# Ten gathers of a recommendation kernel's third part issued in two blocks, with two GpSimd additions between them, and the third part's turning and steps one or two groups later

## The chip, the cores and the metric

The kernel runs as one program on the eight cores of one Trainium2 chip. Cores 0 to 3 lie on one die, cores 4 to 7 on the other. Each core computes 64 of the 512 rows of the batch and never talks to another. The metric is the device time in microseconds of the slowest core, as the median of several runs.

## The reference

For each of 512 samples, 39 rows of 16 floats are fetched from 39 tables by index: `e` has the shape (512, 39, 16). Two layers of pairwise products follow, then a small network on their sums:

```
x1[b,s,d] = relu(sum over h,m of e[b,h,d]  * e[b,m,d] * W1[s,h,m] + b1[s])     s < 128
x2[b,s,d] = relu(sum over h,m of x1[b,h,d] * e[b,m,d] * W2[s,h,m] + b2[s])     s < 128
z = concat(x1.sum(d), x2.sum(d))                                               # 256
h = relu(concat(z, dense_ctx) @ W_top1 + b_top1)                               # 512
h = relu(h @ W_top2 + b_top2)                                                  # 256
y = h @ W_top3                                                                 # (512, 1)
```

In the second layer h runs over the 128 outputs of the first and m over the 39 fields, so W2 is 128 x (39 * 128).

## The kernel before, in words

**Tiling.** A core has 64 samples times 16 values of d, 1024 columns, in eight tiles of 128. The tiles are taken in four *pairs* (numbers 0 to 3). The 64 samples are cut into three *parts* (chunks 0, 1 and 2 in the code, `E = (16, 16, 32)`; the text calls them first, second and third): the first feeds pair 0, the second pair 1, the third pairs 2 and 3.

**Getting a part in.** GpSimd issues one indirect DMA for each column of indices (`emb<-in_tables,rows_sb`): five for each of the first two parts, ten for the third, FH[2] = 10. VectorE multiplies what has landed with masks (`set_apart`, tile `emb_apart`, two instructions). TensorE *turns* it (`turn`: 32 short steps, L564 in the profile) so that fields lie on partitions, ScalarE and VectorE split it in a high and a low half (`x_high_part`, `x_low_part`).

**Layer 1 of a part.** TensorE repeats the fields by a selection matrix (`repeat(c, i)`, L579), eight times; the first repeat is copied by ScalarE (`first_factor`), each of the other seven is multiplied with it by VectorE (`product(c, j)`, tile `prod`, L376), and TensorE multiplies the product with a slice of W1 (`layer1(c, j)`, L589). VectorE adds the bias and clips (`finish_x1`, L382), ScalarE rounds x1 to its high half (`x1_high_part`), VectorE makes the low half (`x1_low_part`, L387) and later the sum over d (`pool_x1`, L393). `scalars` and `copy_scalars` give the fields as per-partition scalars.

**Layer 2.** For each pair there are ten *groups* of four fields (the last of three), each with two *halves*, one for each tile of the pair: 80 banks in the order `L2_ORDER`. Group numbers in this text run through all pairs, 0 to 39: group 12 is the third of pair 1. TensorE fills a bank by three matmuls (high x high, high x low, low x high: L629, L630, L633). 41 banks are taken by VectorE, which multiplies each field's 128 columns with a scalar and adds them up (`add_bank`, L408). The other 39 are scaled by ScalarE (`scale_bank`, L525); the first such bank of each tile goes to `part` itself, and the 31 others go into a ring of six places, `scaled`, from which GpSimd adds them to `part` (L326). At the end of each of the first three pairs GpSimd folds `part` twice (L332, L335). VectorE joins both sums in `finish_x2` (L416, L427, L430), two to three groups into the next pair.

**W2 arrives in ten pieces** and is split in a high half (ScalarE) and a low half (VectorE, `w2_low_piece`, tile `w_low`, L349: 128 x 512 minus 128 x 512, both in SBUF). The first three low halves are made at the start, the other seven one in each of groups 0 to 6.

**What sets the order.** Each engine has its program written out by hand, and waits on semaphores. The steps of the second and third part lie between layer 2's groups: `layer1_behind(at)` is called on VectorE, ScalarE and TensorE behind group `at`, and compares it with four tables: `TURN_AT` (turning; `set_apart` one group earlier), `FIRST_AT` (repeat 0, the first factor, the scalars), `SECOND_AT` (the first product; one in each of seven groups) and `LAG` (how many groups the layer-1 matmul comes behind its product). `X1_AT` follows from them: the group behind which x1 is finished; p1 is summed two groups behind that. For the third part the values before are 6, 9, 10 and 1, so `X1_AT` is 17, and pair 2, which needs this x1, starts with group 20. The second part has its steps in groups 0 to 8 in both kernels. `X1_AT[LAST]` also decides from which group on the ring of PSUM banks of layer 2 has bank 2 as a sixth member (L245).

**The queues.** GpSimd's queue holds all 20 gathers ahead of all its additions: it waits for `x_turned` (first part turned) ahead of the second part's five and for `x1_ready` (first part's x1 done) ahead of the third part's ten. `gathered[LAST]` counts the landings of the ten. `set_apart(2)` on VectorE waits for it, and so does SyncE, ahead of six loads with the weights and inputs of the final layers, which TensorE uses behind group 39 (`mlp_start`).

Of the kernel before, what the change touches and what calls it, by code (L numbers as in the profile page):

```python
# [32 lines left out]
BANK = 512  # L33
# [4 lines left out]
CHUNKS = len(E)  # L38
LAST = CHUNKS - 1
MP = 40  # L40
F = [P // e for e in E]
FH = [MP // f for f in F]
EX = [slice(sum(E[:c]), sum(E[:c + 1])) for c in range(CHUNKS)]
ROWS = [sum(FH[:c]) for c in range(CHUNKS + 1)]
# [5 lines left out]
X_LOW = 64  # L50
# [4 lines left out]
WIDTH = [D * e for e in E]  # L55
# [6 lines left out]
SHIFTS = (M + 1) // 2 + 1  # L62
KG = P // M
L1_ROWS = KG * M
L1_TILES = SHIFTS // KG
# [27 lines left out]

TURN_AT = (None, -1, 6)
FIRST_AT = (None, 0, 9)
SECOND_AT = (None, 1, 10)
LAG = (None, 1, 1)
X1_AT = tuple(at if at is None else at + L1_TILES - 1 + lag for at, lag in zip(SECOND_AT, LAG))  # L100
WARM = (0, 0, 0)
# [3 lines left out]
def fields(g):  # L105
    return range(MG * g, min(MG * (g + 1), M))


def build(nc, args, out):
    (tables, ids, select, fold, w1_fwd, w1_bwd, b1, w2, b2, dense_t, wt1_z, wt1_d, wt2, bt2, ones,  # L110
     wt3) = args
    assert SHIFTS == KG * L1_TILES and max(WIDTH) == BANK and MP <= X_LOW

    with ExitStack() as ctx:
        def sb(name, shape, dt=F32):
            return ctx.enter_context(nc.sbuf_tensor(name, shape, dt))

        def sem(name):
            return ctx.enter_context(nc.semaphore(name))
# [22 lines left out]
        rows_sb = sb("rows_sb", [P, ROWS[-1]], I32)  # L142
        emb = sb("emb", [P, ROWS[-1], D])
# [43 lines left out]
        gathered = [sem(f"gathered{c}") for c in range(CHUNKS)]  # L187
# [6 lines left out]
        x_turned = sem("x_turned")  # L194
# [8 lines left out]
        x1_ready = sem("x1_ready")  # L203
# [31 lines left out]
        def pool_added(bank):  # L235

            return POOL_ORDER.index(bank) + 1
# [63 lines left out]
        @block.gpsimd  # L301
        def _(pool):

            pool.wait_ge(ids_in, 16)
            nc.gpsimd.tensor_tensor(rows_sb[:], ids_sb[:, 0, :], ids_sb[:, 1, :], ALU.add).then_inc(rows_ready, 1)
            pool.wait_ge(rows_ready, 1)
            for c in range(CHUNKS):
                if c == 1:
                    pool.wait_ge(x_turned, 1)
                if c == LAST:  # L310
                    pool.wait_ge(x1_ready, 1)
                for n in range(ROWS[c], ROWS[c + 1]):
                    nc.gpsimd.indirect_dma_start(  # L313
                        out=emb[:, n, :], out_offset=None, in_=tables,
                        in_offset=bass.IndirectOffsetOnAxis(ap=rows_sb[:, n:n + 1], axis=0)
                    ).then_inc(gathered[c], 16)


            for pair in range(PAIRS):
                for bank in [bank for bank in POOL_ORDER if bank[0] == pair]:  # L320
                    _, g, half = bank
                    t, n, width = 2 * pair + half, pool_added(bank), len(fields(g)) * S
                    pool.wait_ge(scaled_ready, act_scaled(bank))
                    if n > 1:
                        pool.wait_ge(part_added, n - 1)
                    nc.gpsimd.tensor_tensor(part[:, t, 0:width], part[:, t, 0:width],  # L326
                                            scaled[:, (n - 1) % SCALED_RING, 0:width], ALU.add).then_inc(part_added, 1)
                if pair == PAIRS - 1:
                    break
                tiles = slice(2 * pair, 2 * pair + 2)  # L330
                pool.wait_ge(part_added, pool_added(last_of(POOL_ORDER, pair)))
                nc.gpsimd.tensor_tensor(part[:, tiles, 0:2 * S], part[:, tiles, 0:2 * S], part[:, tiles, 2 * S:4 * S],  # L332
                                        ALU.add).then_inc(part_folded, 1)
                pool.wait_ge(part_folded, 2 * pair + 1)
                nc.gpsimd.tensor_tensor(part[:, tiles, 0:S], part[:, tiles, 0:S], part[:, tiles, S:2 * S],  # L335
                                        ALU.add).then_inc(part_folded, 1)

        @block.vector
        def _(dve):
# [92 lines left out]
            def layer1_behind(at):  # L432

                for c in range(1, CHUNKS):
                    if c > 1 and at == TURN_AT[c] - 1:
                        set_apart(c)
                    if c > 1 and at == TURN_AT[c]:
                        x_low_part(c)
                    if 0 <= at - SECOND_AT[c] < L1_TILES:
                        product(c, at - SECOND_AT[c])  # L440
                    if at == X1_AT[c]:
# [45 lines left out]
        def _(act):  # L487
# [40 lines left out]
            def layer1_behind(at):  # L528
                for c in range(1, CHUNKS):
                    if c > 1 and at == TURN_AT[c]:  # L530
                        x_high_part(c)
                    if at == FIRST_AT[c]:
                        first_factor(c)
# [22 lines left out]
        def _(pe):  # L556
# [103 lines left out]
            def layer1_behind(at):  # L660
                for c in range(1, CHUNKS):
                    if at == TURN_AT[c]:
                        turn(c)
                    if at == FIRST_AT[c]:
                        repeat(c, 0)
                        scalars(c)
                    j = at - SECOND_AT[c]
                    if 0 <= j - LAG[c] < L1_TILES:
# [134 lines left out]
```

## Time and profile before

| what | value |
|---|---|
| median of 3 runs | 130.93 us (130.57 to 131.79) |
| the profiled execution | 131.81 us |
| its slowest core, span | core 7, 129.7 us |
| other cores, span | 121.2 to 128.9 us |
| core 7: TensorE busy (matmul) | 100.0 us, 77% |
| core 7: VectorE busy | 82.9 us, 64% |
| core 7: GpSimd busy | 66.0 us, 51% |
| core 7: ScalarE busy | 53.9 us, 42% |

The profile is one execution; its span runs from the first to the last instruction of a core, and the time holds a little more than the longest span. A busy share is an average over stages with different limits, so it doesn't say which engine a stage waits for. That is read from the idle time of an engine and from what ended it. All positions in the text are microseconds from the start of the core's span; they belong to core 7 where no core is named. PE is TensorE, DVE VectorE, ACT ScalarE, POOL GpSimd, SP SyncE. Ends of matmuls are modelled.

### The profile page before, as it was taken

To read this page: it belongs to the slowest core of one execution; us is meant where nothing else is said; L and a number is where in the kernel's file an instruction comes from. 1 tells how busy PE (TensorE), PEld (TensorE's weight loads), DVE (VectorE), ACT (ScalarE), POOL (GpSimd) and SP (SyncE) were. 2 spreads that over 40 slices of the span, in tenths; PEclk is the share of its full clock that TensorE was granted. 3 is DMA by queue.
4 is the path that set the end of the run, shared out by engine and by line. 5 is a ranking of instruction groups with operands and counts; after the bars stand their busy time and mean duration, and the time that the engine had idled before them with its cause. 6 is when DMAs were issued, how large, how long until landed. Compare 5 with 4: busy or idle time off the path is not lost.

```text
span 129.7 us, 1619 instructions; the slowest of 8 cores (121.2 to 129.7 us)
## 1 busy us (share of the span) xinstructions
PE 100.0 (77%) x470; PEld 78.5 (61%) x470; DVE 82.9 (64%) x231; ACT 53.9 (42%) x176; POOL 66.0 (51%) x62
## 2 busy tenths in 40 slices
PE   0000168999527799799999999999859999996794
PEld 0000167887324577687755677788557878885792
DVE  2201914456063975958988774799997879999211
ACT  0312118415300633355737335588724688860000
POOL 0275027438782447405814473387947397883000
PEclk9999999999995559999999999999995999999655
DMA  3995499101010640000000000000000000000000
GB/s 100 179 236 139 128 208 230 13 0 13 5 8 5 217 122 0 0 3 5 0 0 0 0 0 0 0 5 0 5 0 0 0 0 3 0 0 0 0 0 0
DMA packets 4423, 5.26 MB, mean 41 GB/s; under 512 B 1564, under 2 KB 2652, under 8 KB 4415
## 3 DMA queue, kind: packets, MB, share of 16 engines
q1 hardware_dynamic: 3254, 3.73, 11.3%
q10 hardware_dynamic: 521, 1.28, 3.7%
q0 software_dynamic: 640, 0.17, 2.2%
q8 instruction: 3, 0.05, 0.2%
q14 instruction: 5, 0.04, 0.1%
HBM read 5.17 MB, written 0.00 MB: 40 GB/s over the span
## 4 chain that ended last, share of the span: by engine, by line
PE 56%; DVE 25%; issue 8%; DMA 8%; ACT 1%; ACTq 1%; another core or an unknown queue 0%; DVEq 0%
PE banks L589 11%; DVE acc L408 11%; PE banks L633 10%; PE banks L629 10%; PE banks L630 10%; DMA w_bwd_sb<-in_w_bwd 8%; PE banks L564 5%; PE banks L579 3%; PE banks L715 3%; DVE w_low L349 3%; DVE p L393 2%; DVE prod L376 2%; PE banks L707 2%; DVE x L427 1%; DVE x L416 1%
## 5 line engine op out<-in xcount | busy, mean ns | idle before, releaser
L326 POOL TENSOR_TENSOR part<-part,scaled 128x512 f32<-128x512 f32 (+1 forms) x31 | 39.7, 1281 | 31.4 <-ACT scaled L525 29.8
L525 ACT ACTIVATE scaled<-banks,x 128x128 f32<-128x128 f32 x121 | 33.8, 375 | 32.7 <-PE banks L633 32.7
L408 DVE SCALAR_TENSOR_TENSOR acc<-banks,x,acc 128x128 f32<-128x128 f32 x143 | 39.5, 340 | 8.4 <-PE banks L633 8.2
L629 PE MATMUL banks<-w_high,x_high 128*128 128x512 f32 (+1 forms) x80 | 34.0, 425 | 1.8 <-DVE acc L408 1.8
L633 PE MATMUL banks<-w_high,x_low 128*128 128x512 f32 (+1 forms) x80 | 33.0, 412 | 0.0
L630 PE MATMUL banks<-w_low,x_high 128*128 128x512 f32 (+1 forms) x80 | 32.9, 411 | 0.0
L313 POOL DMA_INDIRECT emb<-in_tables,rows_sb x20 | 19.5, 973 | 14.8 <-PE banks L564 6.5
L589 PE MATMUL banks<-prod,w_sb 117*128 117x256 f32 (+1 forms) x42 | 18.9, 542 | 7.2 <-issue 3.9
L629 PEld LDWEIGHTS banks<-w_high,x_high 128*128 128x128 f32 x80 | 16.2, 202 | 7.1 <-DVE acc L408 3.0
L564 PE MATMUL banks<-fold_sb,emb_apart 128*40 128x16 f32 (+1 forms) x96 | 7.2, 229 | 15.8 <-DVE emb_apart L358 15.8
L633 PEld LDWEIGHTS banks<-w_high,x_low 128*128 128x128 f32 x80 | 16.1, 202 | 3.9 <-DVE x_low L387 0.4
L630 PEld LDWEIGHTS banks<-w_low,x_high 128*128 128x128 f32 x80 | 16.0, 200 | 3.2 <-issue 0.2
L564 PEld LDWEIGHTS banks<-fold_sb,emb_apart 128*40 128x40 f32 x96 | 6.9, 163 | 16.4 <-issue 16.0
L589 PEld LDWEIGHTS banks<-prod,w_sb 117*128 117x128 f32 x42 | 8.4, 230 | 11.2 <-issue 5.6
L376 DVE TENSOR_TENSOR prod<-first,banks 117x256 f32<-117x256 f32 (+1 forms) x21 | 10.4, 504 | 7.0 <-issue 5.3
L579 PE MATMUL banks<-x_split,select_sb 104*117 104x256 f32 (+1 forms) x24 | 13.9, 602 | 1.1 <-DVE x_split L366 1.1
L525 ACT ACTIVATE part<-banks,x 128x128 f32<-128x128 f32 x32 | 8.8, 381 | 4.4 <-PE banks L633 4.4
L495 ACT CAST w_high<-w_raw 128x512 fp32r<-128x512 f32 (+1 forms) x10 | 5.8, 609 | 7.4 <-DMA w_raw<-in_w 6.6
L349 DVE TENSOR_TENSOR w_low<-w_raw,w_high 128x512 fp32r<-128x512 f32 (+1 forms) x10 | 8.0, 817 | 0.0
L579 PEld LDWEIGHTS banks<-x_split,select_sb 104*117 104x117 f32 x24 | 5.3, 235 | 3.6 <-issue 2.8
L408 DVE SCALAR_TENSOR_TENSOR acc<-banks,x,b_rep 128x128 f32<-128x128 f32 x8 | 2.8, 344 | 4.9 <-remote 3.9
L345 DVE TENSOR_TENSOR w_sb<-w_fwd_sb,w_bwd_sb 117x896 f32<-117x896 f32 x1 | 1.1, 1092 | 6.7 <-DMA w_bwd_sb<-in_w_bwd 6.7
(43 smaller groups left out, 63.5 us busy)
## 6 DMA issues: line engine op xcount, KB each, us to landing
w_raw<-in_w SPq DMA_DIRECT2D x9, 256.0 KB, 3.9
wt_z_sb<-in_wt_z SPq DMA_DIRECT2D x1, 512.0 KB
wt_sb<-in_wt SPq DMA_DIRECT2D x1, 512.0 KB
w_fwd_sb<-in_w_fwd ACTq DMA_DIRECT2D x1, 409.5 KB
w_bwd_sb<-in_w_bwd ACTq DMA_DIRECT2D x1, 409.5 KB
select_raw<-in_select ACTq DMA_DIRECT2D x1, 396.5 KB
emb<-in_tables,rows_sb POOLq DMA_INDIRECT x20
w_raw<-in_w SPq DMA_DIRECT2D x1, 192.0 KB
```

The source lines that it names most:

```text
L313: nc.gpsimd.indirect_dma_start(out=emb[:, n, :], out_offset=None, in_=tables, in_offset=bass.IndirectOffsetOnAxis(ap=rows_sb[:, n:n + 1], ...
L326: nc.gpsimd.tensor_tensor(part[:, t, 0:width], part[:, t, 0:width], scaled[:, (n - 1) % SCALED_RING, 0:width], ALU.add).then_inc(part_adde ...
L349: nc.vector.tensor_tensor(w2_low[:, pieces(n)], w2_raw[:, pieces(n)], w2_high[:, pieces(n)].bitcast(F32), ALU.subtract).then_inc(w2_low_re ...
L376: nc.vector.tensor_tensor(prod[:, n % PROD_RING, 0:WIDTH[c]], first[:, COLS[c]], factor, ALU.mult).then_inc(prod_ready, 1)
L408: nc.vector.scalar_tensor_tensor(acc[:, odd, t, :], src, scalar, b2_rep[:] if opens and k == 0 else acc[:, odd, t, :], ALU.mult, ALU.add). ...
L525: last = nc.scalar.mul(dst[:, k * S:(k + 1) * S], l2_dst(bank)[:, k * S:(k + 1) * S], x0[:, t, m:m + 1])
L564: last = nc.tensor.matmul(turned(c)[:, d * E[c]:(d + 1) * E[c]], emb_apart[:, c, :, d], fold_sb[:, FOLD[E[c]]], start=True, stop=True)
L579: nc.tensor.matmul(rep_bank_of(c, i), select_sb[:, i * L1_ROWS:(i + 1) * L1_ROWS], x_split[:, COLS[c]], start=True, stop=True).then_inc(re ...
L589: nc.tensor.matmul(x1_bank[:, 0:WIDTH[c]], w1_sb[:, j, :], prod[:, n % PROD_RING, 0:WIDTH[c]], start=(j == 0), stop=(j == L1_TILES - 1)).t ...
L629: nc.tensor.matmul(dst, x1_high[:, tile], w2_high[:, cols], start=True, stop=False)
L630: nc.tensor.matmul(dst, x1_high[:, tile], w2_low[:, cols], start=False, stop=False)
L633: nc.tensor.matmul(dst, x1_low[:, tile], w2_high[:, cols], start=False, stop=True).then_inc(l2_made, 1)
```

## The change

The ten gathers of the third part are issued in blocks given by a new table, `GATHERS = (5, 0, 5)`: five where all ten were, none behind GpSimd's first addition and five behind its second. The third part's turning moves from group 6 to 8 (and `set_apart` with it from 5 to 7), its first repeat, first factor and scalars from 9 to 10, its products from groups 10 to 16 to 11 to 17, its layer-1 matmuls from 11 to 17 to 12 to 18, its x1 from behind group 17 to behind group 18, and its p1 from 19 to 20. No instruction is added or taken away.

```diff
-TURN_AT = (None, -1, 6)
-FIRST_AT = (None, 0, 9)
-SECOND_AT = (None, 1, 10)
+GATHERS = (5, 0, 5)
+TURN_AT = (None, -1, 8)
+FIRST_AT = (None, 0, 10)
+SECOND_AT = (None, 1, 11)
...
-            for c in range(CHUNKS):
-                if c == 1:
-                    pool.wait_ge(x_turned, 1)
-                if c == LAST:
-                    pool.wait_ge(x1_ready, 1)
-                for n in range(ROWS[c], ROWS[c + 1]):
-                    nc.gpsimd.indirect_dma_start(
-                        out=emb[:, n, :], out_offset=None, in_=tables,
-                        in_offset=bass.IndirectOffsetOnAxis(ap=rows_sb[:, n:n + 1], axis=0)
-                    ).then_inc(gathered[c], 16)
+            def gather(c, n):
+                nc.gpsimd.indirect_dma_start(
+                    out=emb[:, n, :], out_offset=None, in_=tables,
+                    in_offset=bass.IndirectOffsetOnAxis(ap=rows_sb[:, n:n + 1], axis=0)
+                ).then_inc(gathered[c], 16)
+
+            for n in range(ROWS[0], ROWS[1]):
+                gather(0, n)
+            pool.wait_ge(x_turned, 1)
+            for n in range(ROWS[1], ROWS[2]):
+                gather(1, n)
+            pool.wait_ge(x1_ready, 1)
+            for n in range(ROWS[LAST], ROWS[LAST] + GATHERS[0]):
+                gather(LAST, n)
...
                     nc.gpsimd.tensor_tensor(part[:, t, 0:width], part[:, t, 0:width],
                                             scaled[:, (n - 1) % SCALED_RING, 0:width], ALU.add).then_inc(part_added, 1)
+                    if n < len(GATHERS):
+                        for k in range(sum(GATHERS[:n]), sum(GATHERS[:n + 1])):
+                            gather(LAST, ROWS[LAST] + k)
```

## Rows read from the trace of the kernel before

**Rows 1.** Cores view: span and mean granted clock, median of each die.
```profile
die 0 (median of its cores): 123.8 us, clock 0.935
...
die 1 (median of its cores): 128.9 us, clock 0.921
```

**Rows 2.** Core 7 stretches: length, each engine busy (count), clock, DMA share, GB/s.
```profile
52.70:63.50 10.80, 10.57 (x69) 8.67 (x70) 8.82 (x27) 5.17 (x17) 5.16 (x5) 1.00 0.01 2
...
63.50:84.30 20.80, 20.63 (x81) 14.32 (x80) 15.99 (x45) 10.34 (x37) 9.78 (x8) 1.00 0.00 0
...
84.30:95.30 11.00, 9.22 (x40) 7.11 (x38) 10.93 (x29) 7.64 (x29) 9.27 (x8) 1.00 0.01 3
...
95.30:113.60 18.30, 18.26 (x77) 14.99 (x78) 15.54 (x54) 12.29 (x45) 12.46 (x12) 0.91 0.00 0
```

**Rows 3.** GpSimd timeline, core 7: start us, us, engine, line, operation, [idle before].
```profile
31.38 1.40 POOL L313 DMA_INDIRECT emb<-in_tables,rows_sb  x1 [0.27 <-issue]
...
39.11 0.95 POOL L313 DMA_INDIRECT emb<-in_tables,rows_sb  x1 [0.27 <-issue]
...
43.70 2.95 POOL L326 TENSOR_TENSOR part<-part,scaled 128x512 f32<-128x512 f32 x2 [3.65 <-ACT scaled L525]
...
48.37 1.28 POOL L326 TENSOR_TENSOR part<-part,scaled 128x512 f32<-128x512 f32 x1 [1.71 <-ACT scaled L525]
...
53.22 1.47 POOL L326 TENSOR_TENSOR part<-part,scaled 128x512 f32<-128x512 f32 x1 [1.35 <-ACT scaled L525]
```

**Rows 4.** Timeline of ScalarE, core 7.
```profile
42.48 2.17 ACT L525 ACTIVATE scaled<-banks,x 128x128 f32<-128x128 f32 x8 [7.66 <-PE banks L633]
```

**Rows 5.** Timeline of VectorE, core 7, groups 1 to 6.
```profile
35.89 0.35 DVE L408 SCALAR_TENSOR_TENSOR acc<-banks,x,b_rep 128x128 f32<-128x128 f32 x1 [3.93 <-remote]
...
46.92 0.68 DVE L349 TENSOR_TENSOR w_low<-w_raw,w_high 128x512 fp32r<-128x512 f32 x1
...
51.11 1.31 DVE L349 TENSOR_TENSOR w_low<-w_raw,w_high 128x512 fp32r<-128x512 f32 x1
...
52.68 0.88 DVE L358 TENSOR_TENSOR emb_apart<-emb,fold_sb 128x320 f32<-128x320 f32 x2
...
54.52 0.59 DVE L349 TENSOR_TENSOR w_low<-w_raw,w_high 128x384 fp32r<-128x384 f32 x1
```

**Rows 6.** Timeline of TensorE, core 7, groups 6 to 10.
```profile
52.81 0.70 PE L589 MATMUL banks<-prod,w_sb 117*128 117x256 f32 x2 [0.84 <-DVE prod L376]
...
53.56 2.43 PE L564 MATMUL banks<-fold_sb,emb_apart 128*40 128x32 f32 x32
...
57.42 0.60 PE L589 MATMUL banks<-prod,w_sb 117*128 117x256 f32 x2
...
63.50 0.40 PE L579 MATMUL banks<-x_split,select_sb 104*117 104x512 f32 x1
```

**Rows 7.** Timeline of SyncE, core 7.
```profile
41.37 0.30 SPq L290 DMA_DIRECT2D dense_sb<-in_dense_t  x1
```

**Rows 8.** Timeline of TensorE, core 7, groups 17 to 23.
```profile
80.96 1.02 PE L589 MATMUL banks<-prod,w_sb 117*128 117x512 f32 x2
...
84.28 0.39 PE L629 MATMUL banks<-w_high,x_high 128*128 128x512 f32 x1
...
95.34 0.50 PE L629 MATMUL banks<-w_high,x_high 128*128 128x512 f32 x1 [1.81 <-DVE acc L408]
```

**Rows 9.** Timeline of VectorE, core 7, around the third part's x1.
```profile
82.20 0.74 DVE L382 TENSOR_SCALAR x<-banks,b_sb 128x512 f32<-128x512 f32 x1
...
83.64 0.69 DVE L387 TENSOR_TENSOR x_low<-x,x_high 128x512 fp32r<-128x512 f32 x1 [0.69 <-ACT x_high L512]
...
90.18 1.35 DVE L416 TENSOR_TENSOR x<-acc 128x256 f32<-128x256 f32 x1
```

**Rows 10.** Timeline of core 0, GpSimd, then VectorE.
```profile
39.88 7.37 POOL L326 TENSOR_TENSOR part<-part,scaled 128x512 f32<-128x512 f32 x5
...
43.42 2.70 DVE L358 TENSOR_TENSOR emb_apart<-emb,fold_sb 128x320 f32<-128x320 f32 x2
```

More of the change, by code:

```diff
@@ L111, in build @@
      wt3) = args
-    assert SHIFTS == KG * L1_TILES and max(WIDTH) == BANK and MP <= X_LOW
+    assert sum(GATHERS) == FH[LAST] and SHIFTS == KG * L1_TILES and max(WIDTH) == BANK and MP <= X_LOW
     with ExitStack() as ctx:
```

## The prediction

> **What bounds the kernel now.** I read the cores first. The second die's median core takes 128.9 us and the first die's 123.8 us [rows 1], so the time is set on the second die, by core 7 with 129.7 us, and a gain on the first die alone moves nothing. The profiled execution took 131.81 us, 2.11 us more than that span. The sum below is made against it; the median of the runs shown is 130.93 us, 0.88 us lower, and the difference that I find is put on that median.
>
> Then the stretches of core 7 [rows 2]. From 52.70 to 63.50 TensorE is busy 10.57 of 10.80 us, from 63.50 to 84.30 for 20.63 of 20.80 us at full granted clock: there only its own work counts. From 84.30 to 95.30 it is VectorE that is full (10.93 of 11.00 us), and TensorE has 1.78 us to spare. From 95.30 to 113.60 TensorE is full again, with a granted clock of 0.91.
>
> Third, GpSimd's timeline. Its ten gathers of the third part run until 40.06 us, yet the first addition starts at 43.70, after 3.65 us of idle time that ends with ScalarE [rows 3]. ScalarE itself had stood still for 7.66 us before 42.48 [rows 4], and VectorE for 3.93 us before 35.89, with a releaser that the trace doesn't know [rows 5]. On core 0 the picture is the other one: the five additions that had piled up run from 39.88 without a gap, 7.37 us, and `emb_apart`, which VectorE makes beside them, takes 2.70 us [rows 10] in place of 0.88 us on core 7 [rows 5]. So the gathers do hold the additions back on the first die, and do not on the die that sets the time.
>
> **The change part by part, on core 7.**
>
> *First five gathers, then two additions.* ScalarE has scaled nothing before 42.48 [rows 4], so both additions stay where they are: from 43.70 for 2.95 us, to 46.65 [rows 3]. What VectorE does beside them meets the same additions as before. Cost 0. If that standstill is gone, this cover is gone too: see the first rival.
>
> *The second block.* Still ten gathers, none added. One takes 0.95 us and 0.27 us to the next [rows 3], so five go from 46.65 to 52.75 us. The last starts at 51.5. SyncE, which waits for the landing of all ten, woke at 41.37 [rows 7] after the last gather of before started at 39.11, 2.26 us later, so the landing is now at 53.8 us. The third addition, which started at 48.37, waits until 52.75, and the fifth, ready at 53.22, keeps the queue of three busy until 52.75 + 3 x 1.28 = 56.6 us. Nobody waits for an addition there: the ring has six places and VectorE wants the sums only in group 12. SyncE's six loads for the final layers move from 41.37 to 53.8 us; they are used only by the final layers, behind 113.60 [rows 2]. Cost 0 both.
>
> *What VectorE meets.* A piece of `w_low` takes 0.68 us beside nothing, and 1.31 us where an addition runs beside it (the one at 51.11) [rows 5]. That piece now lies beside gathers, takes 0.68 us and ends at 51.79: 0.63 us gained. TensorE was waiting for just this, 0.84 us for the product behind it [rows 6]. The next piece was 2.10 us behind the end of that one (54.52 less 52.42), with 0.88 us of `emb_apart` in it [rows 5], which goes two groups later: it is due at 51.79 + 2.10 - 0.88 = 53.0 us. Now the third addition is beside it until 54.03, so it ends 0.59 us behind that, at 54.62. The layer-1 matmul behind it can start 0.39 us later (52.42 to 52.81 before), at 55.0 us.
>
> *Turning, from group 6 to 8.* Before, that layer-1 matmul started at 57.42, as 2.43 us of turning lay ahead of it [rows 6]. From there to the end of group 10 (63.50) there were 6.08 us; the 2.43 us now lie inside: 55.0 + 6.08 + 2.43 = 63.5 us, no gain. But the waits for x1 of the second part (TensorE is in group 9 when VectorE and ScalarE make it) now lie under the turning, so the 0.63 us can come through. Bounds 0 and 0.63 us; I take 0.5, nearer the upper one, because TensorE waited 0.84 us for this product. `emb_apart` is now due about 57 us, one matmul pair ahead of the turning, when the landing (53.8) is 3 us old and the additions (56.6) are over.
>
> *The other steps of the third part* (first factor and scalars 9 to 10, seven repeats, products and layer-1 matmuls one group later, p1's sum from 19 to 20) are the same instructions between the same neighbours, in a stretch where TensorE's sum is the time. Cost 0. PSUM bank 2 joins layer 2's ring one group later; in 63.50 to 84.30 TensorE is idle for 0.17 us only [rows 2], so no bank is waited for: 0, and at worst one bank's addition, 1 us.
>
> *The last layer-1 matmul has one group of cover instead of two.* It started at 80.96 and pair 2's first bank at 84.28: 3.32 us [rows 8]. x1_high was ready at 83.64, where x1_low starts [rows 9], 2.68 us behind the matmul. The 3.32 us hold that matmul (1.02 us, partly overlapped), group 18 and the three-field group 19, so a full group is about 1.4 us. Group 18 now lies ahead of the matmul, so the cover is 1.9 us and TensorE stops for 0.8 us; for x1_low (0.69 us more, against two of a group's six matmuls, 0.47 us) another 0.2 us. Of this 1.0 us the full-VectorE stretch takes most: TensorE waits 1.81 us at 95.34 anyway [rows 8]. VectorE starts that stretch 1.4 us later but with four additions of group 18 (1.04 us) done, so 0.4 us late. Bounds 0 (all absorbed) and +1.0; I take +0.3.
>
> Sum: -0.5 + 0.3 = -0.2 us; 131.6 us against the profiled execution, 130.7 us on the median. On core 0 the two-fold collision at 43.42 (2.70 - 0.88 = 1.8 us) would go, which the slowest core doesn't feel.
>
> **The rivals.** What counts as a difference here is 1%, 1.31 us: faster is below 129.6, slower above 132.2.
>
> *The second die gets part of its 5.1 us back* [rows 1]. For it: the standstills [rows 4, 5] fall in the stretch in which ten gathers run on every core, and ScalarE starts again at 42.48, 1.1 us after the tenth has landed [rows 7]; with five, they could end 6 us sooner. Against it: first-die cores run the same gathers and don't stand still, and the second block can bring back what the first saves. Half of the gap is 2.5 us: 130.7 - 2.5 = 128.2 us. In this case the gain of core 0 counts too. Chance 0.27.
>
> *The clock doesn't fall behind 95.30.* The granted clock is 0.91 over 18.3 us [rows 2], 1.65 us lost, behind the 1.81 us wait, which shrinks by the 0.6 us that TensorE already stood still. For: a shorter wait. Against: the engine still waits 1.2 us. 130.7 - 1.65 = 129.1 us. Chance 0.10.
>
> *Slower: the late x1 of the third part.* Its place is pair 2's first bank. If VectorE doesn't absorb the stop, 1.0 us counts in place of 0.3, and the two halts around 84 us pull the granted clock down once more, 1.65 us as above: 130.7 + 0.7 + 1.65 = 133.1 us. It decides once TensorE's stop at group 20 passes 1.4 us, the 1.81 us less VectorE's 0.4. For: cover halves. Against: VectorE's queue is what ends the stretch (its sum at 90.18 took 1.35 us beside an addition) [rows 9]. Chance 0.13.
>
> *Slower: the second block of gathers is held up.* Beside a `w_low` piece (31.28 on VectorE) the gather at 31.38 took 1.40 us [rows 3]. Five of these need 8.4 us, to 55.0, landing about 56: still in time for 57 us. From 1.8 us each on, VectorE waits in `set_apart`, the turning and all of TensorE's queue behind it; with two VectorE operations in each gather (1.22 + 2 x 0.68 us) the block ends at 59.6, lands at 60.9, and costs 3.9 us: 134.6 us. Against it: of the third part's ten one alone took over 0.95 us. Chance 0.07.
>
> The Trainium skill, SBUF — State Buffer, section "A bandwidth-pool intuition that's wrong", speaks for this rival: a transfer issued by GpSimd that takes about 620 ns alone takes about 3100 ns beside a VectorE copy, since GpSimd can't write its descriptors until VectorE gives up the port they share. By that factor of five the block would last some 25 us, an estimate from that page, and the time would pass 145 us. The trace shows 1.40 us for the slowest [rows 3], so the factor is not taken, and the chance is that of the milder form above.
>
> **How the numbers follow.** The likeliest case, that the collisions and the late x1 nearly cancel, has 0.43 and gives 130.7 us, by itself 129.7 to 132.0 us (bounds -0.63 and +1.0, with the bank's 1 us seldom). With 0.27 for 128.2, 0.10 for 129.1, 0.13 for 133.1 and 0.07 for 134.6: faster 0.37, same 0.43, slower 0.20. The range reaches from 127.0 (the first rival with somewhat more than half of the gap) to 133.2 us.
>
> **What would show it.** Right: GpSimd adds twice, gathers five times, then adds three times without a gap on core 7; the piece of `w_low` in group 5 at 0.68 us; TensorE's matmul in group 6 no longer waits 0.84 us; the turning starts near 57 us; one new stop of TensorE ahead of pair 2, 0.8 to 1.0 us, and less than 1.8 us of waiting in group 23. Wrong: VectorE idle in front of `emb_apart` released by a gather; ScalarE's standstill before its first scaled bank shorter than 7 us or moved; the second die's median closer to the first's.

## The result and the profile after

The changed kernel takes 125.97 us in the median of four runs (125.47 to 126.77), the kernel before 130.81 us in the median of its four runs (130.57 to 131.79). The ratio is 0.964 with a 95% interval from 0.954 to 0.974: faster by 4.8 us. The forecast was 130.7 us with a range down to 127.0 us, so the time lies under the range. The ratios in this document are formed from the fast runs alone, those in which neither die falls back at a lower clock: in experiment 7 these are three of ten runs (127.51 to 129.27 us), for the kernel before beside experiments 5 to 8 three of 13 (128.93 to 130.73 us), and in experiments 1 and 2 too few for a ratio. The profiled execution took 125.47 us, its slowest core 123.4 us; before it was 131.81 us and 129.7 us.

The cores view of the changed kernel, answering to [rows 1]:

```profile
core 3: 123.4 us, clock 0.951
...
core 7: 121.1 us, clock 0.957
die 0 (median of its cores): 122.8 us, clock 0.959
die 1 (median of its cores): 121.0 us, clock 0.957
```

The second die was 5.1 us behind; it is now 1.8 us ahead. Core 7 went from 129.7 to 121.1 us, the first die's median only from 123.8 to 122.8 us. Experiment 5 will show that the die that stands still can change from one profile to the next, and that in this one it is the first. So like goes with like: the die that stands still, called the hit die from here on, went from 128.9 to 122.8 us, the other from 123.8 to 121.0 us.

The timelines of VectorE and ScalarE on core 7 (start, us, engine, line, operation, idle before), the places of [rows 5] and [rows 4]. Lines behind 300 are 9 higher than before, so L417 was L408 and L534 was L525:

```profile
33.86 0.35 DVE L417 SCALAR_TENSOR_TENSOR acc<-banks,x,b_rep 128x128 f32<-128x128 f32 x1 [1.50 <-PE banks L642]
...
35.39 1.14 ACT L534 ACTIVATE scaled<-banks,x 128x128 f32<-128x128 f32 x4 [0.90 <-PE banks L642]
```

VectorE's stop of 3.93 us is 1.50 us, and ScalarE's of 7.66 us is 0.90 us, with a known releaser. The first bank is scaled at 35.39 and no longer at 42.48 us. Core 7 is not on the hit die here; on core 3, which is hit, ScalarE's stop is 0.80 us, ahead of 35.75, and VectorE's is the 2.65 us shown below.

GpSimd, VectorE, TensorE and SyncE on core 3, now the slowest; answering to [rows 3], [rows 5], [rows 6] and [rows 7]:

```profile
36.98 1.27 POOL L332 TENSOR_TENSOR part<-part,scaled 128x512 f32<-128x512 f32 x1 [3.34 <-ACT scaled L534]
40.24 1.29 POOL L332 TENSOR_TENSOR part<-part,scaled 128x512 f32<-128x512 f32 x1 [1.99 <-ACT scaled L534]
41.67 1.23 POOL L310 DMA_INDIRECT emb<-in_tables,rows_sb  x1
...
46.82 0.94 POOL L310 DMA_INDIRECT emb<-in_tables,rows_sb  x1 [0.27 <-issue]
47.78 7.25 POOL L332 TENSOR_TENSOR part<-part,scaled 128x512 f32<-128x512 f32 x5
...
35.28 0.35 DVE L417 SCALAR_TENSOR_TENSOR acc<-banks,x,b_rep 128x128 f32<-128x128 f32 x1 [2.65 <-PE banks L642]
...
45.75 0.68 DVE L358 TENSOR_TENSOR w_low<-w_raw,w_high 128x512 fp32r<-128x512 f32 x1
...
47.72 1.79 DVE L358 TENSOR_TENSOR w_low<-w_raw,w_high 128x384 fp32r<-128x384 f32 x1
...
51.63 2.26 DVE L367 TENSOR_TENSOR emb_apart<-emb,fold_sb 128x320 f32<-128x320 f32 x2
...
49.89 0.70 PE L598 MATMUL banks<-prod,w_sb 117*128 117x256 f32 x2 [0.86 <-DVE prod L385]
...
52.56 2.69 PE L573 MATMUL banks<-fold_sb,emb_apart 128*40 128x32 f32 x32
...
50.13 0.30 SPq L291 DMA_DIRECT2D dense_sb<-in_dense_t  x1
```

The order on GpSimd is the one that was forecast, 5 to 7 us earlier: the first addition starts at 36.98 and not at 43.70 us, the second block at 41.67 and not at 46.65 us. There are five additions behind the block, not three, since the banks behind them come earlier too. VectorE still stops for 2.65 us at 35.28, on a core of the *first* die. I come back to that.

TensorE and VectorE around the third part's x1, core 3; answering to [rows 8] and [rows 9]:

```profile
81.12 0.50 PE L638 MATMUL banks<-w_high,x_high 128*128 128x512 f32 x1 [0.50 <-ACT x_high L521]
...
86.64 0.41 DVE L425 TENSOR_TENSOR x<-acc 128x256 f32<-128x256 f32 x1
87.09 0.42 DVE L436 TENSOR_TENSOR x<-x,part 128x256 f32<-128x256 f32 x1
```

TensorE stops for 0.50 us ahead of pair 2, and its wait of 1.81 us at group 23 [rows 8] is gone altogether: no row in its place waits. The sum at L425 takes 0.41 us where it took 1.35 us [rows 9].

Where the 6.3 us between the two profiled executions lie is read from two marks: the start of pair 2's first bank, which needs the third part's x1, and the times at which TensorE updates the semaphore of its finished layer-2 banks. A complete record has 81 of these updates, one for each of the 80 banks and one at the kernel's end. Some are missing on some cores, so I count from the last one backwards; the 25th from the end is bank 57.

```
kernel, core     pair 2's first bank   25th update from the end   last
before, core 7          84.28                 100.41             130.74
after, core 3           81.12                  94.05             124.40
```

3.2 us are won ahead of pair 2, 3.2 us in the stretch behind its start (16.1 us against 12.9 us), and nothing in the last 30.3 us. The part ahead of pair 2 is won although TensorE waits there at three places of the third part's layer 1 and x1: 0.27 us at 61.89, 0.89 us at 65.52 and 0.50 us at 81.12 on core 3, against one such wait of 0.17 us in the kernel before (at 65.47 on core 7).

### The profile page after: what moved, and what is told of

Same layout as the page of the kernel before. It is cut to its first block, busy times and chain, and to the rows that moved or that the text cites. A ratio compares the mean times of both kernels' runs of the same rounds, so it can differ in the third digit from the quotient of the medians.

```text
span 123.4 us, 1619 instructions; the slowest of 8 cores (120.2 to 123.4 us)
## 1 busy us (share of the span) xinstructions
PE 97.4 (79%) x470; PEld 76.4 (62%) x470; DVE 83.0 (67%) x231; ACT 54.1 (44%) x176; POOL 65.7 (53%) x62
## 4 chain that ended last, share of the span: by engine, by line
PE 62%; DVE 21%; DMA 8%; issue 5%; ACT 1%; ACTq 1%; DVEq 0%
PE banks L638 13%; PE banks L642 12%; PE banks L639 12%; PE banks L598 11%; DMA w_bwd_sb<-in_w_bwd 8%; DVE acc L417 7%; PE banks L573 5%; DVE w_low L358 3%; PE banks L588 3%; PE banks L724 3%; DVE prod L385 3%; DVE emb_apart L367 2%; PE banks L716 2%; DVE x L436 1%; PE banks L651 1%
## 5 line engine op out<-in xcount | busy, mean ns | idle before, releaser
L534 ACT ACTIVATE scaled<-banks,x 128x128 f32<-128x128 f32 x121 | 34.1, 373 | 27.1 <-PE banks L642 24.9
L417 DVE SCALAR_TENSOR_TENSOR acc<-banks,x,acc 128x128 f32<-128x128 f32 x143 | 39.5, 341 | 3.2 <-PE banks L642 3.2
L638 PE MATMUL banks<-w_high,x_high 128*128 128x512 f32 (+1 forms) x80 | 32.9, 411 | 0.5 <-ACT x_high L521 0.5
L642 PE MATMUL banks<-w_high,x_low 128*128 128x512 f32 (+1 forms) x80 | 31.7, 396 | 0.0
L639 PE MATMUL banks<-w_low,x_high 128*128 128x512 f32 (+1 forms) x80 | 31.6, 395 | 0.0
L638 PEld LDWEIGHTS banks<-w_high,x_high 128*128 128x128 f32 x80 | 15.4, 192 | 5.3 <-issue 1.0
L642 PEld LDWEIGHTS banks<-w_high,x_low 128*128 128x128 f32 x80 | 15.3, 191 | 3.8 <-DVE x_low L396 0.5
L639 PEld LDWEIGHTS banks<-w_low,x_high 128*128 128x128 f32 x80 | 15.5, 193 | 2.9 <-issue 0.2
L573 PEld LDWEIGHTS banks<-fold_sb,emb_apart 128*40 128x40 f32 x96 | 7.0, 162 | 16.1 <-issue 15.9
L588 PE MATMUL banks<-x_split,select_sb 104*117 104x256 f32 (+1 forms) x24 | 13.4, 582 | 1.1 <-DVE x_split L375 1.1
L534 ACT ACTIVATE part<-banks,x 128x128 f32<-128x128 f32 x32 | 9.0, 384 | 5.4 <-PE banks L642 2.9
L417 DVE SCALAR_TENSOR_TENSOR acc<-banks,x,b_rep 128x128 f32<-128x128 f32 x8 | 2.8, 346 | 4.8 <-PE banks L642 4.8
```

What stands on the lines that cost most here:

```text
L417: nc.vector.scalar_tensor_tensor(acc[:, odd, t, :], src, scalar, b2_rep[:] if opens and k == 0 else acc[:, odd, t, :], ALU.mult, ALU.add). ...
L534: last = nc.scalar.mul(dst[:, k * S:(k + 1) * S], l2_dst(bank)[:, k * S:(k + 1) * S], x0[:, t, m:m + 1])
L573: last = nc.tensor.matmul(turned(c)[:, d * E[c]:(d + 1) * E[c]], emb_apart[:, c, :, d], fold_sb[:, FOLD[E[c]]], start=True, stop=True)
L588: nc.tensor.matmul(rep_bank_of(c, i), select_sb[:, i * L1_ROWS:(i + 1) * L1_ROWS], x_split[:, COLS[c]], start=True, stop=True).then_inc(re ...
L638: nc.tensor.matmul(dst, x1_high[:, tile], w2_high[:, cols], start=True, stop=False)
L639: nc.tensor.matmul(dst, x1_high[:, tile], w2_low[:, cols], start=False, stop=False)
```

## The experiments

Three theories at the start. **A:** ten gathers in one run delay TensorE's semaphore updates on the cores of one die, and the cut ends this. **B:** the second die is slow by itself, or the later turning and steps bring the gain. **C:** the late x1 costs something. Eight experiments follow. The kernel before was timed beside them in two sets, with a median of 131.43 us (experiments 1 to 4) and 131.41 us (5 to 8).

### 1. The blocks alone

```
 GATHERS = (5, 0, 5)
-TURN_AT = (None, -1, 8)
-FIRST_AT = (None, 0, 10)
-SECOND_AT = (None, 1, 11)
+TURN_AT = (None, -1, 6)
+FIRST_AT = (None, 0, 9)
+SECOND_AT = (None, 1, 10)
```

> The gathers in blocks of five and five, the tables of before (turning in group 6, factors in 9 and 10). Theory A (ten gathers without a break beside the start of layer 2 make the second die's cores stand still until the tenth has landed, the cut ends that): about 126 us, 4.5 us under the kernel before, VectorE of core 7 idle under 2 us ahead of its additions at 33 to 36 us, ScalarE under 2 us ahead of its first scaled bank. But the second block lands near 50 to 52 us and the turning is due in group 6, so a wait of 0 to 2 us ahead of emb_apart is possible: 126 to 128 us. Theory B (the later turning and steps bring the gain, the blocks nothing): 130.5 to 131 us, with the standstills of 3.9 and 7.7 us still there.

Measured: 131.23 us (129.85 to 131.45) against 131.43 us. The standstill is shorter, as theory A wants, though VectorE's 2.58 us is over the 2 us that I had expected, and yet nothing is won that these runs can tell. VectorE, TensorE and SyncE on core 7 of this kernel:

```profile
35.29 0.35 DVE L417 SCALAR_TENSOR_TENSOR acc<-banks,x,b_rep 128x128 f32<-128x128 f32 x1 [2.58 <-PE banks L642]
...
50.00 2.29 DVE L367 TENSOR_TENSOR emb_apart<-emb,fold_sb 128x320 f32<-128x320 f32 x2 [3.23 <-DMA emb<-in_tables,rows_sb]
...
50.96 2.71 PE L573 MATMUL banks<-fold_sb,emb_apart 128*40 128x32 f32 x32 [3.32 <-DVE emb_apart L367]
...
49.92 0.30 SPq L291 DMA_DIRECT2D dense_sb<-in_dense_t  x1
```

`emb_apart`, due in group 6, waits 3.23 us for a gather: the landing at 49.92 us is what it waits for, and TensorE waits 3.32 us behind it. I had expected 0 to 2 us here. So one wait took the other's place.

### 2. The tables alone

```
-GATHERS = (5, 0, 5)
+GATHERS = (10,)
```

> All ten gathers ahead of the first addition as before, the turning and steps of the third part one or two groups later as in the changed kernel. Theory A (the blocks alone bring the gain): 130.3 to 131.0 us, the same as before, cores 4 to 7 with VectorE and ScalarE standing still until the tenth gather has landed at about 41 us, die medians 4 to 5 us apart. Theory B (the tables bring it): 126 to 127 us, both dies level.

Measured: 130.86 us (130.29 to 131.89) against 131.43 us, as theory A had it. The dies are far apart, and ScalarE on core 7 still stands, until 1.1 us behind the tenth landing (SyncE's row):

```profile
die 0 (median of its cores): 119.4 us, clock 0.957
die 1 (median of its cores): 126.9 us, clock 0.944
...
42.00 2.18 ACT L534 ACTIVATE scaled<-banks,x 128x128 f32<-128x128 f32 x8 [7.71 <-remote]
...
40.92 0.30 SPq L291 DMA_DIRECT2D dense_sb<-in_dense_t  x1
```

The first die, where nothing stands still, is at 119.4 us, against 123.8 us in the kernel before [rows 1]: 4.4 us between two profiles. Part of that was there before the change could act, as the cores reach layer 2 at other times (core 1 by 2.2 us earlier); counted from the first bank's update to the end, the tables are worth 2.0 to 3.3 us on the four cores. The second die hides this.

So each half of the change by itself brings next to nothing (-0.2 and -0.6 us in the medians, less than the runs scatter), and both bring 4.8. The two are in series: with the ten gathers in one run the standstill holds, with the early turning the landing of the second block does.

### 3. The changed kernel with the third part's x1 one group earlier

```
-FIRST_AT = (None, 0, 10)
-SECOND_AT = (None, 1, 11)
+FIRST_AT = (None, 0, 9)
+SECOND_AT = (None, 1, 10)
```

> The changed kernel with the factors of the third part in groups 9 and 10 again, so that the last layer-1 matmul has two groups of cover; the turning stays in group 8. If the late x1 costs something (TensorE stood still for 0.50 us at 81.12 on core 3 and the engine's queue lost that): 125.2 to 125.6 us, 0.4 us under the changed kernel, and no stop of TensorE ahead of pair 2. If VectorE's full stretch behind it absorbs the stop: the same as the changed kernel within 0.3 us. If the later x1 was what removed the 1.81 us wait in group 23: that wait comes back and the time is 0.5 to 1.5 us above the changed kernel, 126.5 to 127.5 us.

Measured: 128.22 us (127.16 to 128.78), ratio to before 0.967 (0.952 to 0.983). The changed kernel, timed again in experiment 5, took 125.75 us, and 125.97 us at first: the *late* x1 is worth 2.5 us, with no run of one kernel inside the range of the other. That is the opposite of theory C, and more than the third expectation's 0.5 to 1.5 us. Against experiment 1, from which this kernel differs in the turning alone (group 8 in place of 6), it is 3.0 us faster. The wait in group 23 is back, with 1.80 to 1.82 us on all eight cores. It is the same in every profile: all cores of the four kernels with the early x1 (before, experiments 1, 3 and 4) wait 1.79 to 1.82 us there, and no core of the kernels with the late x1 does. VectorE and GpSimd, then TensorE, core 7 of this kernel:

```profile
86.68 1.35 DVE L425 TENSOR_TENSOR x<-acc 128x256 f32<-128x256 f32 x1
88.06 1.40 DVE L436 TENSOR_TENSOR x<-x,part 128x256 f32<-128x256 f32 x1
...
86.45 5.56 POOL L332 TENSOR_TENSOR part<-part,scaled 128x512 f32<-128x512 f32 x4 [0.60 <-ACT scaled L534]
...
50.72 0.70 PE L598 MATMUL banks<-prod,w_sb 117*128 117x256 f32 x2 [0.83 <-DVE prod L385]
...
80.78 0.39 PE L638 MATMUL banks<-w_high,x_high 128*128 128x512 f32 x1
...
89.65 0.40 PE L642 MATMUL banks<-w_high,x_low 128*128 128x512 f32 x1
91.84 0.64 PE L638 MATMUL banks<-w_high,x_high 128*128 128x512 f32 x1 [1.80 <-DVE acc L417]
92.28 0.63 PE L639 MATMUL banks<-w_low,x_high 128*128 128x512 f32 x1
...
94.84 0.63 PE L642 MATMUL banks<-w_high,x_low 128*128 128x512 f32 x1
```

Two things are to be seen. GpSimd's additions start at 86.45, 0.23 us ahead of the first of VectorE's two sums, which then take 1.35 and 1.40 us. And behind the 1.80 us wait TensorE's matmuls take 0.63 us each in place of 0.39 us: the lower of the clock's two levels (1.2 GHz in place of 2.4), for 3.4 us. Six of the eight cores show such rows behind the wait; cores 0 and 5 don't.

### 4. No third-part gathers, the tables of before

```
-GATHERS = (5, 0, 5)
+GATHERS = (0,)
(tables as in experiment 1; set_apart(2) waits for and reads rows of the first two parts;
 SyncE's loads for the final layers wait for the twelfth addition on VectorE's side)
```

> The tables of before and no gather for the third part at all; emb_apart of the third part reads rows of the first two parts in their place, so the third part's embeddings are left out of the result. Theory A: no standstill on either die, die medians within 1 us, 124.5 to 126 us. Theory B (the second die is slow by itself, whatever GpSimd does): the standstills of 3.9 and 7.7 us stay and the time is 129 to 131 us, with the 5 us between the dies.

Measured: 125.95 us (125.52 to 126.52), ratio 0.956 (0.939 to 0.972). No core stands still: theory B, the second die slow by itself, is out. But the spans are of two kinds, 119.3 to 120.5 us on five cores and 122.6 to 123.5 us on three. The three have a clock of 0.936 to 0.943, the five 0.955 to 0.960. A pair of each:

```profile
core 1: 119.3 us, clock 0.955
core 2: 123.5 us, clock 0.937
...
core 6: 122.9 us, clock 0.936
core 7: 120.3 us, clock 0.958
die 0 (median of its cores): 121.4 us, clock 0.949
die 1 (median of its cores): 120.4 us, clock 0.958
```

### 5. The changed kernel again

No edit.

> The changed kernel once more, unedited, as the measure for the runs beside it. All theories: 125.5 to 127 us. Theory A (the gathers delay the semaphore updates of TensorE on the cores of one die, and the die can be either): the cores of one die have updates missing and bunched until about 35.4 us, the other die's cores none.

Measured: 125.75 us (125.42 to 126.08), ratio 0.969 (0.957 to 0.981). This time it is cores 4 to 7, the second die, whose updates are missing or bunched; in the changed kernel's first profile it was cores 0 to 3. The other die's cores have all 81, evenly spaced, both times. VectorE, GpSimd and TensorE on core 7:

```profile
36.09 0.35 DVE L417 SCALAR_TENSOR_TENSOR acc<-banks,x,b_rep 128x128 f32<-128x128 f32 x1 [2.83 <-PE banks L642]
...
87.48 0.42 DVE L425 TENSOR_TENSOR x<-acc 128x256 f32<-128x256 f32 x1
...
88.02 8.66 POOL L332 TENSOR_TENSOR part<-part,scaled 128x512 f32<-128x512 f32 x6 [2.07 <-ACT scaled L534]
...
50.71 0.70 PE L598 MATMUL banks<-prod,w_sb 117*128 117x256 f32 x2 [0.86 <-DVE prod L385]
...
81.93 0.50 PE L638 MATMUL banks<-w_high,x_high 128*128 128x512 f32 x1 [0.50 <-ACT x_high L521]
```

This kernel and that of experiment 3 pass the same matmul at 50.71 and 50.72 us on core 7, and end at 124.0 and 126.7 us. The marks cut those 2.7 us up. This kernel starts pair 2's first bank 1.15 us *later* (81.93 against 80.78). From there to the 25th update from the end (94.87 against 96.93) it takes 12.9 us in place of 16.15, 3.2 us less. The remaining 0.6 us lie behind that. GpSimd's additions start at 88.02, 0.54 us behind the sum at 87.48, which takes 0.42 us: the collision is gone, and with it the wait and the low clock behind it.

### 6. All ten gathers behind the second addition

```
-GATHERS = (5, 0, 5)
+GATHERS = (0, 0, 10)
```

> The changed kernel with no gather ahead of the first addition and all ten behind the second one, from about 39 to 51 us. Theory A1 (updates are delayed wherever GpSimd's gathers run, as long as they run): no stop of VectorE or ScalarE up to 38 us, but bunched updates on one die between 39 and 53 us, the turning late by 3 to 6 us there, 129 to 132 us. Theory A2 (only gathers beside the start of layer 2, up to about 42 us, do it): no bunched updates anywhere; ten gathers from 39 us end at 51.3, land near 53, and the turning that was due at about 49.5 waits some 4 us: 127 to 129 us, all cores alike.

Measured: 132.20 us (132.00 to 132.84), ratio 1.020 (1.002 to 1.037). This tells A1 (updates are late wherever gathers run) from A2 (only beside the start of layer 2). Up to 38 us no core is late. Then, on core 7, while the gathers go on until 53.11 us; TensorE, VectorE and GpSimd:

```profile
48.31 0.47 PE L588 MATMUL banks<-x_split,select_sb 104*117 104x256 f32 x1
...
54.62 1.22 PE L598 MATMUL banks<-prod,w_sb 117*128 117x256 f32 x2 [4.43 <-DVE prod L385]
...
50.42 1.12 DVE L417 SCALAR_TENSOR_TENSOR acc<-banks,x,acc 128x128 f32<-128x128 f32 x4 [2.65 <-PE banks L642]
...
54.14 0.42 DVE L385 TENSOR_TENSOR prod<-first,banks 117x256 f32<-117x256 f32 x1 [2.11 <-issue]
...
52.17 0.95 POOL L310 DMA_INDIRECT emb<-in_tables,rows_sb  x1 [0.27 <-issue]
```

The repeat of 48.31 ended at 48.78 us, and the product that needs it starts at 54.14, 5.4 us later, just behind the update's record (54.06) and 1.0 us behind the last gather's end on GpSimd. On core 1 of the other die the same addition on VectorE waits 0.47 us and the product follows at once. So A1: the delay follows the gathers, and it again holds one die (missing updates on cores 4 to 7 alone). In time it costs nothing here, since every core waits for the gathers anyway: core 1, with all its updates, waits 5.34 us ahead of the turning, and both die medians are level (125.3 and 125.1 us). The time is just above what A1 said, by the landing that A2 also gave: this run's place, and not its time, decides between the two.

### 7. The gathers in pairs

```
-GATHERS = (5, 0, 5)
+GATHERS = (2, 2, 2, 2, 2)
```

> The changed kernel with the ten gathers in pairs: two ahead of the first addition and two behind each of the first four. Theory A1: five short delays in place of two, none as long as one bank's time, no stop over 1 us in front of the first scaled bank on any core, dies level: 124.8 to 126 us. Theory A3 (a delay comes with the first gathers whatever their number): VectorE's stop of 2 to 2.7 us near 33 to 35 us stays on one die, and the time is that of the changed kernel, 125.5 to 127 us.

Measured: 131.02 us (127.51 to 132.05), ratio 0.989 (0.973 to 1.005): not told apart from the kernel before, and worse than both expectations. No core stands still early; even on the second die, where single updates are missing, VectorE does not. The loss is elsewhere. GpSimd, VectorE and TensorE on core 4:

```profile
49.20 1.29 POOL L332 TENSOR_TENSOR part<-part,scaled 128x512 f32<-128x512 f32 x1
50.65 0.96 POOL L310 DMA_INDIRECT emb<-in_tables,rows_sb  x1 [0.16 <-POOL part L332]
...
54.28 1.97 DVE L367 TENSOR_TENSOR emb_apart<-emb,fold_sb 128x320 f32<-128x320 f32 x2 [2.57 <-DMA emb<-in_tables,rows_sb]
...
54.91 2.71 PE L573 MATMUL banks<-fold_sb,emb_apart 128*40 128x32 f32 x32 [2.45 <-DVE emb_apart L367]
```

The last two gathers start at 50.65 and 51.92. With four additions ahead of them they land at 54.2 us, 4 us behind the landing of experiment 1's second block, and the turning waits for it, 2.3 to 3.5 us on the eight cores. Expectation A3 (any first gather brings the long stop) is out.

### 8. No third-part gathers, the tables of the changed kernel

The edit of experiment 4, with 8, 10 and 11 in the tables.

> The tables of the changed kernel, and no gather for the third part (emb_apart of the third part reads rows of the first two parts, so its embeddings are left out of the result). This is what remains with the gathers' whole cost taken away. If the later x1 removes the stop in group 23 and the half clock behind it on the cores where the run without gathers and with the earlier tables had them (123.5 us against 119.3 us): all spans 119 to 121.5 us and 123 to 124.5 us in time. If it removes nothing: as that run, 125.5 to 126.5 us.

Measured: 125.20 us (124.91 to 126.62), ratio 0.969 (0.954 to 0.984). The spans are 119.6 to 122.8 us, the clock 0.954 to 0.971 on all cores: the three cores with a longer span of experiment 4 have gone. In time, however, only 0.75 us went (125.95 to 125.20), less than the 1.5 to 3 us expected. The cores start at different times, so a span is not the whole of the time. Against the changed kernel (125.75 us) it is 0.55 us. Both differences lie within the scatter of the runs, so all that can be said is that the third part's ten gathers now cost little, about half a microsecond by the medians.

## Why the prediction was wrong

**What bounds the kernel** was read rightly: the second die, core 7, stopped in VectorE and ScalarE [rows 4, 5]. That the gathers do not hold the additions back on the die that sets the time was the failed reading. There they hold back TensorE's *updates*, and through them everything. The rows of before show it when they are put side by side. On core 7 of before, TensorE's last matmul of the sixth bank started at 33.75 and lasted 0.40 us, so six banks were done by 34.15; VectorE sat idle until 35.89 and ScalarE until 42.48. The first six recorded updates of the layer-2 semaphore, as the trace has them:

```
before, core 0:  29.16 29.86 30.90 31.59 32.49 33.19   (81 records)
before, core 7:  30.83 33.66 35.87 40.99 42.45 42.58   (80; tenth landing 41.37)
after,  core 3:  30.80 33.79 35.26 35.34 35.73 39.00   (78; five gathers end at 33.64)
exp. 4, core 7:  29.75 30.45 31.48 32.18 33.08 33.78   (81)
```

On core 7 of before the first bank's record is missing, so 30.83 is the second bank's. The third bank was done by 31.84 and its update stands at 33.66, the fourth by 32.56 and at 35.87, the fifth by 33.44 and at 40.99, the sixth by 34.15 and at 42.45. The engine that takes the bank starts 0.02 or 0.03 us behind each of these updates: ScalarE at 33.68, VectorE at 35.89 and 41.01, ScalarE at 42.48. The next two updates follow at 42.58 and 42.63, where a bank's matmuls alone take 0.7 us on core 0. The work was done before; the news of it came late and bunched, the last of it 1.3 us behind the landing of the tenth gather.

*"First five gathers, then two additions. Cost 0."* This is the step that failed. The argument was that ScalarE has scaled nothing before 42.48, so the additions stay. But the standstill was a consequence of the thing that was being cut. With five gathers ScalarE's stop fell from 7.66 us to 0.80 us on core 3, which is hit, and VectorE, which stopped twice on core 7 of before (3.93 and 3.06 us), stops once, for 1.62 to 3.21 us on the four cores of the hit die; 1.50 us of that is also there on core 7 of the same profile, which isn't hit. Measured: 3.2 us up to pair 2's first bank for all steps ahead of it together, with the new waits of 0.27, 0.89 and 0.50 us already taken off. Experiment 2 differs from the changed kernel in the blocks alone: with the late tables they are worth some 5 us in the medians (130.86 against 125.97 and 125.75), and with the early ones next to nothing (experiment 1). The first rival had the effect, at a chance of 0.27 and 2.5 us, without saying by what way the gathers reach the other engines.

*The second block.* Sized well: five gathers were to take 6.1 us and took 6.1 (41.67 to 47.76). The landing was put at 2.26 us behind the start of the last; it was 3.31 us on core 3 (46.82 to 50.13), 2.3 to 2.4 us on the other seven. It was at 50 and not at 53.8 us, since all came earlier. The rival that the block is held up did not come: the first gather of the block took 1.23 us, the others 0.94. The Trainium skill, SBUF — State Buffer, section "A bandwidth-pool intuition that's wrong", has 3100 ns in place of 620 for a transfer issued by GpSimd beside a VectorE copy. No gather of the third part here kept GpSimd for more than 1.52 us (core 2 of the kernel before), and the sum was right to leave the factor out. The cost by which the gathers do hurt others is another one.

*What VectorE meets.* The piece at 45.75 took 0.68 us, as forecast, but the next took 1.79 beside the additions, and TensorE still waited 0.86 us. The 0.63 us did not come through. Nor did the collision of `emb_apart` go (2.26 us at 51.63): it moved from one addition to the next.

*Turning, from group 6 to 8, -0.5 us.* Too small, and for a reason that the text did not have. It sized the step by what VectorE gains and not by the wait that the step avoids. Experiment 1 shows the price of leaving the turning in group 6: 3.3 us of TensorE's waiting for the second block's landing. Experiments 1 and 3 differ in this step alone, and there it is worth 3.0 us (131.23 against 128.22). The forecast had it that `emb_apart` would find its rows 3 us old; 1.5 us was left (50.13 to 51.63).

*The late x1, +0.3 us.* Wrong sign. The stop was 0.50 us and not 0.8 to 1.0. What it pushes back is GpSimd's run of additions, which then starts behind the first of VectorE's two sums and 0.13 us behind the start of the second (87.22 us on core 3 after), and not ahead of both: 1.35 and 1.40 us become 0.41 and 0.42, 1.9 us together, and the 1.81 us wait of [rows 8], of which the forecast left 1.2, vanishes. Experiment 3 against 5 gives -2.5 us in time. From pair 2's first bank to the 25th update from the end, core 7 takes 16.15 us in experiment 3 and 12.9 us in experiment 5. Core 0 of experiment 3, which waits for the same 1.81 us but keeps the full clock, takes 14.6 us (76.73 to 91.32). So the wait has 1.65 us of the difference and the clock 1.55 us. Against this stand the 1.15 us by which pair 2 starts later: the stop of 0.50 us, and waits for products of the third part, 0.27 and 0.90 us, less a wait of 0.55 us that experiment 3 has at 57.90. The largest of them:

```profile
66.34 1.13 PE L598 MATMUL banks<-prod,w_sb 117*128 117x512 f32 x2 [0.90 <-DVE prod L385]
```

So at equal clock the late x1 is worth some 0.5 us, and the clock makes the difference.

*The rivals.* Two of them came true together: the second die's gap closed, and the clock did not fall (a granted clock of 1.00 from 93.3 to 111.6 us on core 3, where core 7 of before had 0.91). The prediction priced each alone, at 128.2 and 129.1 us. Added, 130.7 - 2.5 - 1.65 = 126.55 us, 0.6 us from the measured time. That closeness is partly luck: up to pair 2's first bank 3.2 us were won and not 2.5, and the 1.65 us of the vanished wait are in neither price. They were not exclusive, and no case held both; that is why the range ended at 127.0. That the clock's stop is tied to the late x1 was also not seen: the rival counted on a wait that shrinks by 0.6 us, and took the late x1 for its opposite.

*The other steps of the third part, cost 0.* This misses too, by about a microsecond. The argument was that the same instructions keep the same neighbours and that TensorE stands still for only 0.17 us in that stretch. On core 3 it waits for products at 61.89 (0.27 us) and at 65.52 (0.89 us), and nearly the same waits stand in experiment 5 (0.27 and 0.90 us on cores 1 and 7). The larger wait is for the product that VectorE makes at 64.79, behind pair 0's two sums; the second of these takes 1.40 us there (63.15) beside an addition of GpSimd that started at 62.94. The final loads at cost 0 fit: the last 30.3 us are the same in both kernels.

**What stays open.** Why it is one die and not the other: the second in the kernel before and in experiments 1, 2, 3, 5, 6 and 7, the first in one profile of the changed kernel. What path the late updates share with the gathers was not measured. What is shown is that layer-2 updates come late, that they do so only while third-part gathers are in flight, and that without these gathers no core has them late or missing. Whether a gather's descriptors, its reads or its own updates do it, is not. Nor are gathers enough by themselves: in experiment 4 the second part's five run from 18.01 to 23.80 us on core 7, and five of TensorE's 25 updates for repeats are missing from its record, all of them between 19.8 and 30.6 us, yet VectorE starts each product in step with core 0 (21.86, 22.91 and 23.98 against 22.18, 23.24 and 24.30 us, always 0.32 or 0.33 us earlier).

One rival was not tested: that the recording of the trace has a part in it. In every profile the die with missing updates is also the one on which about half of the records of DMA landings are missing (core 7 of before has 325, core 0 has 657), and this holds on the second die in experiments 4 and 8 too, where no engine is late. All runs were recorded, so no run here shows whether the updates are late when nothing is recorded.

## What to carry over

When an engine's idle time ends with a releaser that the trace doesn't know, or one engine's finished work is seen late by another, do not take the standstill as fixed: compare the time at which the producer finished with the time at which the consumer woke, and look for what ends just then. Two waits in series hide each other, so test each edit alone and both together before you call one useless; here two edits that brought 0.2 and 0.6 us by themselves brought 4.8 us together. And rivals that can hold at once need a case in which they do.

## What was not expected of the hardware

While GpSimd's indirect gathers for the third part are in flight, TensorE's semaphore updates reach the *other* engines late on the cores of one die. With ten gathers in a run, updates on core 7 that were due at 33.4 to 41.4 us came at 41.0 to 42.6 us, and records of them are missing from the trace. The delay follows the gathers when they move (experiment 6), shrinks with their number (five: a stop of VectorE of at most 3.3 us, on core 5 of experiment 5; pairs: none of that kind), and is absent without them (experiments 4 and 8). It did not show beside the second part's five gathers.

A TensorE that has waited 1.8 us can come back at the lower clock level on some cores and at the full one on others in the same execution: behind the same wait, matmuls took 0.64 and 0.63 us on core 7 of experiment 3 and 0.50 and 0.40 us on its core 0. Whether that wait was there went with the order of two engines: GpSimd's first addition started 0.23 us ahead of VectorE's sum where TensorE waited (86.45 and 86.68 us) and 0.54 us behind it where it didn't (88.02 and 87.48 us).
